# The order of two small copies in the expert loop of a routed transformer kernel

### What is the reference?

```python
# layer 0
h = jnp.einsum('nd,edh->neh', xf, up_w) + up_b
h = jax.nn.silu(h)
ye = jnp.einsum('neh,ehd->ned', h, down_w) + down_b
y = jnp.einsum('ned,ne->nd', ye, comb).reshape(b, s, d)
return y + shared
...
# layer 1
h = jax.nn.gelu(jnp.einsum('bsd,edf->ebsf', x, W1) + b1[:, None, None, :], approximate=False)
eo = jnp.einsum('ebsf,efd->ebsd', h, W2) + b2[:, None, None, :]
out = jnp.einsum('ebsd,bse->bsd', eo, comb)
...
x = x + jnp.tanh(g_ffn[0]) * _L0_ffn_ref(_layernorm(x, axis=-1), ...)
x = x + jnp.tanh(g_ffn[1]) * _L1_ffn_ref(_layernorm(x, axis=-1), ...)
```

### What does the change do?

In every step of VectorE the copies of the weight and the token column (with the wait for the loaded rows and the wait for the scatter of two tiles ago ahead of them) are made after the cut of the hidden tile (layer 1 alone) and the copy of the next tile's transposed rows, and no longer before them. Nothing else is changed.

```diff
--- before.py
+++ after.py
@@ -1726,14 +1726,14 @@
             def step(i):
                 t, p = i.at(0), i.par(0)
                 e = expert_of(dve, t)
+                if split:
+                    cut_hidden(t)
+                if i.has(1):
+                    turn_out(i.at(1), i.par(1))
                 dve.wait_ge(xs_loaded[p], 16 * (i.half(0) + 1))
                 need(dve, y_sent[p], i.half(0) * SENT)
                 nc.vector.tensor_copy(weight[p][:], xs_rows[p][:, :, D])
                 nc.vector.tensor_copy(token[p][:], xs_rows[p][:, :, D + 1]).then_inc(meta_ready, 1)
-                if split:
-                    cut_hidden(t)
-                if i.has(1):
-                    turn_out(i.at(1), i.par(1))
                 dve.wait_ge(y_done, t + 1)
                 nc.vector.tensor_tensor(y_biased[p][:], y_bank[:].rearrange("p (c d) -> p c d", c=TT),
                                         down_bias[:, bass.ds(e, 1), :].to_broadcast((P, TT, D)), ALU.add).then_inc(bias_added, 1)
```

### What does the profiler show before the change?

How to read it: one execution, slowest core, us unless ns; L and a number is a source line. 1 busy time by engine, 2 the same in 40 slices (tenths; PEclk the granted TensorE clock), 3 DMA queues, 4 the chain that set the end, 5 groups by cost and what they waited for, 6 DMA issues and landing times. The chain is left out here.

```text
span 2287.8 us, 42887 instructions
## 1 busy us (share of the span) xinstructions
PE 1726.9 (75%) x13667; PEld 1464.6 (64%) x13668; DVE 1150.3 (50%) x3147; ACT 736.3 (32%) x1397; POOL 729.4 (32%) x626
## 2 busy tenths in 40 slices
PE   3788888888677387745887887888563888887887
PEld 3677777777566266634566665665442888886887
DVE  3454454444166343344545555553265666667664
ACT  2343343443266211112544444443132222222221
POOL 4111111110167555552111111110376633334332
PEclk8898898898788699976988988998676999998999
DMA  4332332331222366644323323320622323323312
GB/s 116 95 83 78 96 89 74 87 82 46 68 81 92 100 113 112 116 92 114 91 75 99 85 78 93 83 68 25 205 72 69 72 65 83 71 67 73 73 30 39
DMA packets 166672, 191.72 MB, mean 84 GB/s; under 512 B 15442, under 2 KB 146868, under 8 KB 166324
## 3 DMA queue, kind: packets, MB, share of 16 engines
q1 hardware_dynamic: 135092, 149.69, 23.1%
q0 software_dynamic: 28416, 40.03, 9.3%
q10 hardware_dynamic: 3072, 0.79, 0.2%
HBM read 113.73 MB, written 75.67 MB: 83 GB/s over the span
## 5 line engine op out<-in xcount | busy, mean ns | idle before, releaser
L653 ACT ACTIVATE a_probs<-a_scores_t 128x384 f32<-128x384 f32 (+1 forms) x512 | 269.7, 545 | 430.9 <-PE a_scores_t L814 224.8
L1760 ACT ACTIVATE e_hidden<-e_h,t_up_bias 128x256 f32<-128x256 f32 x348 | 146.0, 470 | 552.4 <-PE e_h L1794 520.1
L557 DVE TENSOR_REDUCE a_row_max<-a_scores 128x2 f32<-128x512 f32 x256 | 170.7, 686 | 167.6 <-PE a_scores L799 166.0
L1809 PE MATMUL e_y_bank<-e_down_hi,e_hidden_hi 128*128 128x256 f32 x544 | 166.9, 307 | 66.0 <-DVE e_hidden_lo L1716 64.9
L1685 POOL DMA_INDIRECT out_rows<-e_y,e_token x68 | 115.6, 1700 | 308.4 <-DVE e_y L1743 288.4
L419 POOL TENSOR_TENSOR a_rest<-a_qk,a_parts 128x1024 f32<-128x1024 f32 x32 | 67.9, 2122 | 432.5 <-ACT a_parts L590 432.5
L554 DVE TENSOR_REDUCE a_row_max<-a_scores 128x1 f32<-128x128 f32 x256 | 73.0, 285 | 198.2 <-PE a_scores L796 197.0
L1809 PE MATMUL e_y_bank<-e_down_hi,e_hidden_lo 128*128 128x256 f32 x544 | 160.5, 295 | 0.3 <-issue 0.3
L1809 PE MATMUL e_y_bank<-e_down_lo,e_hidden_hi 128*128 128x256 f32 x544 | 160.3, 295 | 0.3 <-issue 0.3
L1794 PE MATMUL e_h<-e_xs_hi,e_up_hi 128*128 128x256 f32 x544 | 155.4, 286 | 2.1 <-DVE e_xs_lo L1706 2.0
L1809 PEld LDWEIGHTS e_y_bank<-e_down_hi,e_hidden_hi 128*128 128x128 f32 x544 | 111.4, 205 | 71.2 <-DVE e_hidden_lo L1716 70.5
(11 more groups left out here) (263 smaller groups left out, 4679.1 us busy)
## 6 DMA issues: line engine op xcount, KB each, us to landing
parts_dram<-a_parts SPq DMA_DIRECT2D x32, 768.0 KB, 4.1
e_xs_rows<-routed_rows_dram SPq DMA_DIRECT2D x76, 258.0 KB, 3.3
a_q_stack<-parts_dram SPq DMA_DIRECT2D x64, 192.0 KB
a_k_stack<-parts_dram SPq DMA_DIRECT2D x64, 192.0 KB
a_ctx_rows<-in_ctx SPq DMA_DIRECT2D x32, 256.0 KB, 11.2
a_q_stack<-parts_dram SPq DMA_DIRECT2D x64, 128.0 KB
a_k_stack<-parts_dram SPq DMA_DIRECT2D x64, 128.0 KB
t_up<-in_L_ffn_W SPq DMA_DIRECT2D x8, 1024.0 KB
```

What stands on the lines that cost most here:

```text
L557: nc.vector.reduce_max(row_max[:, :, h], bank[:].rearrange("p (c t) -> p c t", c=TC), AX_X).then_inc(maxed, 1)
L653: nc.scalar.activation(probs[h % NP][:, 0:width], scores_t[h % 2][:, 0:width], ACT.Exp).then_inc(probs_ready, 1)
L1760: nc.scalar.activation(hidden[:, fc, :], h_bank[g][:, at:at + TS], act_func, bias=routed.up_bias[:, bass.ds(e * FC + fc, 1)]).then_inc(hid ...
L1809: last = nc.tensor.matmul(y_bank[:, c * D:(c + 1) * D], x[:, fc, c * P:(c + 1) * P], w[:, fc, :], start=(fc == 0 and term == 0), stop=(fc ...
```

### How long did it take before?

| what | value |
| --- | --- |
| time, median of 3 | 2288.73 us (2286.37 to 2289.53) |
| profiled execution: time, span | 2289.53 us, 2287.8 us |
| busy share of the span: PE, VectorE, ScalarE, GpSimd | 75%, 50%, 32%, 32% |
| layer 0 expert phase | from about 784 us to about 1000 us, 38 tiles |
| layer 1 expert phase | up to the end, 34 tiles |
| 784 to 990 us: PE busy, VectorE busy, GpSimd busy | 161.54 us, 77.26 us, 117.11 us of 206 us |
| 1960 to 2270 us: PE busy, VectorE busy | 269.30 us, 200.88 us of 310 us |

### What was predicted before the run?

Layer 0's row-load cycle was taken to set the tile time, lengthening from 4.9 to 5.4 us to 5.5 to 6.1 us; 31 tiles times 0.45 us give 14 us, layer 1 about -1 us: 2302 us, within 2289 to 2318 us.

### Did it help?

Slower: a run takes 0.57% more time than it did.

| kernel | median us | ratio to before, 95% interval |
| --- | --- | --- |
| before | 2287.98 (2286.37 to 2289.53, 4 runs) | |
| the change | 2302.47 (2298.32 to 2305.07, 4 runs) | 1.0057, 1.0043 to 1.0072 |
| the change, measured again (before beside it: 2285.61) | 2295.40 (2294.50 to 2301.18, 6 runs) | 1.0045, 1.0026 to 1.0065 |

The change costs 10 to 14 us. (The ratio is not simply the quotient of the two medians.) One warning about its first trace: that execution spans 2283.1 us, while the timed ones took 2298 us and more.

A forecast was written before the change was run, and what follows sets the result against it.

The forecast's parts named there:

- the column copies sit on the cycle that sets the tile time: Layer 0: weight and token copies release the next row load; weight copy to transpose two tiles on 4.11 us, tile 4.88 us.
- A new cycle of one tile: Layer 0: transpose to its copy 0.69 us, copy 0.69 us, then 4.11 to 4.8 us to next transpose; 5.5 to 6.1 us.
- Some 31 tiles times 0.45 us: Layer 0: the loss over tiles not at a change of expert, giving 14 us.
- the tiles at a change of expert losing little: Layer 0: tiles at a change of expert take 7 us anyway and lose little.
- Layer 1 was to gain about 1 us: Layer 1: load some 8 us later still lands in time; cut of the hidden tile starts 0.15 us sooner, about -1 us.
- The strongest way to the other side: Layer 0: the 75 us scatter wait holds TensorE; removing it gains some 0.4 us a tile, ending at 2274 us; faster 0.12.

### Why was the prediction right?

The kernel got slower, by 0.57% when first measured and 0.45% when measured again (2302.47 us where 2302 was forecast). The main cause is that layer 0's next row load is released later: the two column copies that release it now stand behind the transposes of the next tile and their copy. Counted from those transposes, the release came 1.01 us later before and 1.30 us after, and the tile of layer 0 grew from 5.50 to 5.84 us. With the new order in layer 0 alone the kernel took 1.0058 of the time before, with it in layer 1 alone 1.0003. With the release alone taken out of that place by a small staging copy, and all else as changed, the tile fell to 4.82 us and the kernel to 2262.76 us, 0.9912 of the kernel before (0.9890 to 0.9934).

Point by point:

- In layer 0 the transposes wait for their rows, and the column copies sit on the cycle that sets the tile time: right. After the change the transposes waited in 35 tiles for 65.3 us, against 28 tiles and 36.8 us. An addition of 0.68 us ahead of the copies cost 12 us, the same addition behind them nothing that can be told (1.0051 beside 1.0045 of before).
- A new cycle of one tile was forecast: 0.69 us from the transposes to their copy, 0.69 us for the copy, then 4.11 to 4.8 us to the next transposes. Right in shape. The first two terms measure 1.30 us together (0.70 and 0.61 us in one tile of its trace), the last 4.54 us in the mean; that makes 5.84 us, inside the 5.5 to 6.1 us that were forecast (the terms add up to 6.2 us at the upper end). The weight copy starts 0.61 us behind one that takes 0.69 us: in this trace consecutive VectorE instructions overlap a little. The last term is nearly what it was before (4.49 us).
- Some 31 tiles times 0.45 us were to give 14 us, with the tiles at a change of expert losing little. Near, and in part by luck. Over 34 steady tiles the cost is 5.84 - 5.50 = 0.34 us a tile, 11.6 us; measured again, the whole loss was 10 us, and that 2302 us was met so closely the first time is chance. The cost is uneven, as forecast. Before, most changes of expert brought a tile of some 7.5 us, followed by one of 3.9 us: the scatter wait had let the copies that release the load go ahead of the transposes in between (839.23 against 839.61 us), so that the second tile caught up. The eight tiles of the four clearest such pairs grew from 5.78 to 5.89 us in the mean (6.05 us in the second trace), the other 26 from 5.41 to 5.82 us (5.76 us), which is 0.42 and 0.35 us a tile. The 0.45 us doesn't follow from the ranges beside it: 5.5 to 6.1 us against 4.9 to 5.4 us is 0.6 to 0.7 us. These started from a tile of 4.9 us, which was a good one.

```profile
839.23 0.17 DVE L1731 COPY e_weight<-e_xs_rows 128x2 f32<-128x2 f32 x1 [2.31 <-DMA x_mid_dram<-e_y,e_token]
```

- Layer 1 was to gain about 1 us: not seen. With the change in layer 1 alone the ratio is 1.0003 (0.9990 to 1.0015), which holds -1 us and zero alike. In the traces its mean steady tile is 14.60 and 14.65 us in the old order, 14.54 to 14.61 us in the new one, so a gain of that size may be there, but the two overlap. That its load is released later and still lands in time is right: the transposes waited for rows once, at the start of the phase. The forecast had it 8 us later in a tile of 12 us. In the median (most tiles take 12 us, those at a change of expert 24 us) it was issued 1.3 us and one tile of 12.3 us ahead of its transposes before, and 7.3 us ahead of them after, so 6 us later, and it landed 2.7 us after issue.
- The strongest way to the other side, ending at 2274 us, was that VectorE's scatter wait of 75 us really holds TensorE through the late copy of the transposed rows. It fell. The wait did leave that place (75.0 us to nothing), the copy did start earlier (0.7 us after the transposes in nearly every tile, where it had been up to 3.5 us), and the tile still became longer. TensorE had waited for that copy for 7.2 us in 5 tiles only, so there was little to win.

Why the way from the release to the next transposes is so long: in a tile of the trace after the change (weight copy at 814.16, next transposes at 818.53 us) 1.26 us go until SyncE issues the load and 3.11 us until the transposes start. In this trace layer 0's loads landed 2.9 to 4.0 us after issue, 3.3 us in the median, and layer 1's 2.4 to 3.0 us, 2.7 us in the median. The Trainium skill, in "DMA: Bandwidth & Descriptors", section "Anatomy of one DMA — SWDGE (gpsimd) path", gives a fixed part of about 2.0 us for each transfer, most of it at the end of it, and bytes / 436 GB/s on top; for these 258 KB that is an estimate of 2.6 us. That fit is for GpSimd's path while these loads are SyncE's; it is close for layer 1 and 0.7 us short for layer 0, where the measured 3.3 us counts. So the transfer alone is over half of the tile, and in the changed kernel it did not make up for the later release (4.49 us before, 4.54 us after, from release to transposes). It can do so in part: with an addition of 0.68 us ahead of the release that way shortened to 4.19 us, for a reason that is open. The same page's "Rules for kernel authors" advises to issue a transfer early and wait for it late. The kernel with the staging copy does the first, and this case agrees: 1.3% to 1.4% faster than the change, by the ratios to the kernel before (0.9912 against 1.0045 and 1.0057).

### What carries over to other kernels?

Before moving a small instruction, look at which semaphore it raises and who waits for it. Two copies of about 0.2 us each cost little themselves, but they released a load with more than 4 us to go, and their place in the order set the tile time. Where a copy frees one buffer and must wait for another that comes free late, split it: a staging copy of 0.17 us that only frees the buffer brought the kernel to 0.9912 of the time before the change. A wait of 75 us on an engine that is idle anyway is no gain when it goes; ask what the instruction behind it releases.

### What did the runs show that was not expected?

- The start of layer 0's experts varies from one execution to another. The second and third interval between transposes took 14.8 us together in the first trace of the change and 19.2 to 22.3 us in the seven other traces, and its first transposes began at 774.8 us, where the others have 779.0 to 783.4 us. That is why this trace is 10.6 us shorter than the second one of the same kernel. One trace beside one trace would have called the change a gain of 4.7 us; the timed runs and the tile times say the opposite. The short start only made up for the longer tiles (the last transposes of layer 0 start at 999.6 us, before at 998.9 us). The 4.7 us come from behind them, and there it is the trace of the kernel before that is long: from those transposes to its end it takes 1288.9 us, the seven others 1283.5 to 1286.6 us, and among these is the one with the change in layer 0 alone, whose layer 1 has the old order (1283.5 us). In the seven traces with the longer start VectorE and ScalarE both stand still there, for 5.6 to 10.3 us at a time, by a releaser that the trace only calls remote; what it is, is open.
- With the addition ahead of the release, the mean granted TensorE clock over 810 to 985 us was 0.92 where the change had 0.99, and in eight of these tiles the eight down matmuls took 3.1 to 3.4 us where they mostly take 1.9 us. Over two of them the granted clock was 0.50, which is 1.2 of 2.4 GHz. The windows of 810 to 985 us, and of the two down products:

```profile
810.00:985.00 175.00, 134.81 (x578) 105.70 (x578) 79.62 (x202) 24.30 (x58) 90.21 (x58) 0.92 0.58 104
842.50:845.80 3.30, 3.30 (x10) 2.55 (x9) 1.50 (x5) 0.00 (x0) 1.14 (x1) 0.50 0.63 82
866.40:869.70 3.30, 3.30 (x11) 2.77 (x10) 1.44 (x4) 0.00 (x0) 1.15 (x1) 0.50 0.61 75
```

  The longer waits of TensorE came with less granted clock here. It explains little of the 12 us: of the 34 steady tiles, the 20 that hold a slow down product or follow one average 6.17 us, the other 14 average 6.08 us, an estimate of 2 us in all.
